# One-pass relative terms, denser output layers and a re-plumbed start in a windowed-attention, attention and expert kernel

**Trace summary.** The page is one execution under the profiler, slowest core; times in us unless marked ns, Lnnn a source line. Parts: engine busy times, 40 slices in busy tenths (PEclk is TensorE's granted clock), DMA queues, the critical chain, the costliest instruction groups (busy, mean ns, idle before and its releaser), DMA issues.

```text
span 900.5 us, 15570 instructions
## 1 busy us (share of the span) xinstructions
PE 775.0 (86%) x5670; PEld 677.1 (75%) x5670; DVE 457.3 (51%) x1114; ACT 334.8 (37%) x724; POOL 135.1 (15%) x241
## 2 busy tenths in 40 slices
PE   5359989989988998998899899886868899999990
PEld 3347867877877886887688688675757899999990
DVE  3172465675765767356576756655354422222223
ACT  5103134443442442334145244233336344444430
POOL 5000000001201111020112102102121321212210
PEclk9965789998997997589699799869989799999996
DMA  7890762102102111010211120073832111111116
GB/s 223 215 223 10 168 160 80 38 18 75 55 23 70 46 37 56 25 52 20 72 46 36 36 75 25 28 211 98 256 80 83 55 41 41 46 41 40 42 36 218
DMA packets 56032, 72.16 MB, mean 80 GB/s; under 512 B 6371, under 2 KB 45119, under 8 KB 55703
## 3 DMA queue, kind: packets, MB, share of 16 engines
q1 hardware_dynamic: 52550, 64.17, 26.2%
q0 software_dynamic: 3408, 7.02, 2.3%
HBM read 27.26 MB, written 23.17 MB: 56 GB/s over the span
## 4 chain that ended last, share of the span: by engine, by line
PE 72%; DVE 16%; issue 3%; SPq 2%; DMA 2%; ACT 2%; POOL 2%; DVEq 0%; ACTq 0%; POOLq 0%
PE ps L2070 8%; PE ps L1727 7%; PE ps L1728 6%; PE ps L1769 6%; PE ps L2053 6%; PE ps L2054 6%; PE ps L1912 3%; PE ps L1813 3%; PE ps L1885 3%; DVE max_rows_a L1212 3%; PE ps L1851 3%; PE ps L1936 3%; PE ps L1837 3%; DVE den L1232 3%; PE ps L1732 2%
## 5 line engine op out<-in xcount | busy, mean ns | idle before, releaser
L2053 PE MATMUL ps<-rows_t,w_tile 97*128 97x128 f32 x468 | 91.1, 276 | 2.1 <-DVE rows_t L1442 2.1
L2054 PE MATMUL ps<-rows_t,w_tile 96*128 96x128 f32 x468 | 90.5, 274 | 0.0
L2070 PE MATMUL ps<-w_exp,hid_t 128*128 x468 | 85.0, 333 | 1.9 <-DVE y_out L1450 1.4
L1274 DVE TENSOR_REDUCE max_b<-ps 128x3 f32<-128x384 f32 x96 | 48.9, 550 | 68.7 <-PE ps L1953 67.4
L1769 PE MATMUL ps<-s_q,rel_w 128*128 128x96 f32 x512 | 80.3, 319 | 2.1 <-DMA s_q<-staged_a 1.1
L1433 DVE COPY w_tile<-w_exp 96x768 f32 x39 | 21.7, 556 | 114.6 <-PE ps L2054 112.9
L2070 PEld LDWEIGHTS ps<-w_exp,hid_t 128*128 128x128 f32 x468 | 76.9, 194 | 3.4 <-issue 3.3
L1769 PEld LDWEIGHTS ps<-s_q,rel_w 128*128 128x128 f32 x512 | 73.8, 207 | 3.1 <-DMA s_q<-staged_a 1.7
L839 ACT ACTIVATE probs_a<-ps 98x392 f32<-98x392 f32 x96 | 47.9, 499 | 75.2 <-PE ps L1840 72.9
L2053 PEld LDWEIGHTS ps<-rows_t,w_tile 97*128 97x128 f32 x468 | 72.9, 191 | 3.0 <-DVE rows_t L1442 3.0
L2054 PEld LDWEIGHTS ps<-rows_t,w_tile 96*128 96x128 f32 x468 | 71.0, 191 | 0.0
(11 more groups left out here) (224 smaller groups left out, 1676.0 us busy)
## 6 DMA issues: line engine op xcount, KB each, us to landing
xs_dram<-blank SPq DMA_DIRECT2D x32, 388.0 KB, 8.9
w_exp<-in_e_w SPq DMA_DIRECT2D x16, 576.0 KB
ks_a<-staged_a SPq DMA_DIRECT2D x32, 192.0 KB, 3.4
qs_b<-staged_b SPq DMA_DIRECT2D x32, 192.0 KB, 3.0
ks_b<-staged_b SPq DMA_DIRECT2D x32, 192.0 KB, 3.2
tile_x<-xs_dram SPq DMA_DIRECT2D x39, 97.0 KB, 1.9
w_exp<-y_dram SPq DMA_DIRECT2D x8, 384.0 KB, 5.8
rel_w<-in_rel_tables SPq DMA_DIRECT2D x1, 1792.0 KB, 9.6
```

Source lines behind the costliest of these rows:

```text
L1274: ins = dv.tensor_reduce(max_b3[:, h, :], BANK_C[:, h % 3, 0:384].rearrange("p (a k) -> p a k", a=3), AX.X, ALU.max, negate=True).then_inc ...
L2053: pe.matmul(dst, w1_tile[t % 2][:, 0, cols], rows_t[t % 2][:, 0, :], start=True, stop=False)
L2054: ins = pe.matmul(dst, w1_tile[t % 2][0:DC, 1, cols], rows_t[t % 2][0:DC, 1, :], start=False, stop=True)
L2070: ins = pe.matmul(TILE_Y[:, 0:D], hid_t[t % 2][:, f, :], w_exp[:, bass.ds(e, 1), 2 * MLP + f * D:2 * MLP + (f + 1) * D].rearrange("p e d - ...
```

**Timings so far.**

| | before |
|---|---|
| time, median of 3 runs (us) | 903.49 (895.8 to 913.22) |
| span of the profiled execution (us) | 900.5 |
| TensorE, matmul busy | 775.0 us, 86% |
| TensorE, weight load busy | 677.1 us, 75% |
| VectorE busy | 457.3 us, 51% |
| ScalarE busy | 334.8 us, 37% |
| GpSimd busy | 135.1 us, 15% |
| DMA | 72.16 MB, of it 12.4 MB blank rows (32 x 388 KB) |
| chain that ended last | TensorE 72%, VectorE 16%, issue 3%, DMA and its queue 4% |

**Reference program.**

```python
# layer 1: attention in 14x14 windows, 12 heads of 16 channels, then an MLP
attn = einsum('bqc,bkc->bqk', q * scale, k)
rel_h = einsum('bhwc,hkc->bhwk', r_q, rel_pos_h[coords])      # the relative terms
rel_w = einsum('bhwc,wkc->bhwk', r_q, rel_pos_w[coords])
attn = softmax(attn + rel_h[:, :, :, :, None] + rel_w[:, :, :, None, :])
x = shortcut + (attn @ v) @ proj_w + proj_b                  # an output layer
x = x + gelu(layer_norm(x) @ fc1_w + fc1_b) @ fc2_w + fc2_b
# layer 2: causal attention, 12 heads, 256 tokens to an image
x = x + attention(layer_norm(x)) @ lin_w.T + lin_b           # an output layer
# layer 3: 8 experts, each token goes to its best 2
x = x + sum over the 2 of gate_e * (gelu(ln(x) @ w1[e] + b1[e]) @ w2[e] + b2[e])
```

**Patch.**

- **Relative terms.** The query rows and the tables become fp32r (one pass). High and low parts of both are laid in the slot's 64 rows, so that one product holds high x high, high x low and low x high. A subtraction on VectorE makes the low queries; eight transfers instead of two place the rows. The tables are rounded on the chip once.
- **Window attention's normalising** goes the way of the causal attention's: transpose 32x32 blocks, a reciprocal of 8 sums to a partition, multiply, transpose back. The values' products write pixel order themselves, so that the 60 outer columns become products of 28 and of 32.
- **Output layers** add two blocks of rows instead of three: the first two groups of heads share one.
- **Start.** The key rows come by five transfers (2.2 MB) in place of four copies on ScalarE and VectorE. The padding keys are worked out in place, without the trip through DRAM. Loads are split and ordered by first use; memsets move behind the first norm.
- **Blank rows** are no longer filled in ahead (32 transfers): eight indirect transfers on GpSimd write those behind each expert's last row, near the end.
- Norms are cut into statistics and application, with other VectorE work between. Loops replace unrolled lists, with the same order of pieces.

```diff
-            rel_w = sb("rel_w", [P, 2 * WS, P])
+            rel_w = sb("rel_w", [P, 2 * WS, P], F32R)
-            s_q = sb("s_q", [P, PAIRS, TOK])
+            s_q = sb("s_q", [P, PAIRS, TOK], F32R)
...
             def queries_in_a(i):
-                for e in range(2):
-                    sp.dma_start(s_q[SLOT * e:SLOT * e + HD, :, :], staged_a[:, e, :]).then_inc(q_in_a, 16)
+                for part, ready, staged in ((0, qh_a, 0), (1, ql_a, 6)):
+                    sp.wait_ge(ready, i + 1)
+                    for e in range(2):
+                        for twice in range(2):
+                            first = SLOT * e + REL * twice + HD * part
+                            sp.dma_start(s_q[first:first + HD, :, :].bitcast(F32), staged_a[:, staged + e, :]
+                                         ).then_inc(q_in_a, 16)
...
             def values_a(g):
-                for k in range(2):
-                    ...
-                        ins = pe.matmul(BANK_Z[r:r + 32, WIN:TOK], v_a[:, 2 + k, h, :],
-                                        probs_a[:, slot // 2 % 3, slot % 2, 2 * WIN + k * OUT:2 * WIN + (k + 1) * OUT],
+                for piece, at, n in ((whole[:, 0:WS, WS:S], 0, EDGE), (whole[:, WS:S, :], EDGE, OUT - EDGE)):
+                    for k in range(2):
+                        ...
+                            ins = pe.matmul(piece[r:r + 32], v_a[:, 2 + k, h, :],
+                                            probs_a[:, slot // 2 % 3, slot % 2, first:first + n],
...
             def normalise_a(g):
-                    dv.stream_shuffle(den[:, :], src, [HD] * 32).then_inc(dn_a, 1)
-                    dv.reciprocal(den[:, :], den[:, :]).then_inc(rc_a, 1)
-                    for dst, val, d in zip(window_pieces(...), win_order(...), win_order(...)):
-                        ins = dv.tensor_tensor(dst[:, 0], val[:, 0], d[:, 0], ALU.mult)
+                    dv.transpose(o_heads_a[:, :], BANK_Z[:, 0:TOK]).then_inc(dn_a, 1)
+                    dv.reciprocal(sums_a[:, :], blocks[:, :, HD]).then_inc(rc_a, 1)
+                    dv.tensor_tensor(dst, blocks[:, :, 0:n], sums_a[:, :].unsqueeze(2).to_broadcast(...), ALU.mult)
+                    if g:
+                        dv.transpose(o_a[:, g - 1, :], (pack_a if g == 1 else o_heads_a)[:, :]).then_inc(ot_a, 1)
...
             def output(bank, o, w, done, first, last):
-                    for g in range(GROUPS):          # 3
+                    for g in range(PACKS):           # 2
...
+            def tables_low(i):                       # VectorE, once; tables_high on ScalarE likewise
+                    dv.wait_ge(rel_in, REL_IN)
+                    for s in (0, SLOT):
+                        for to, cols, raw in table_blocks(s, rows):
+                            ins = dv.tensor_copy(rel_tmp[rows, to].bitcast(F32R), raw)
+                        for to, cols, raw in table_blocks(s, rows):
+                            ins = dv.tensor_tensor(rel_w[rows, to, cols], raw, rel_tmp[rows, to], ALU.subtract)
...
+            def key_rows(i):                         # SyncE, once
+                    for dst, src in row_loads:       # 5 transfers
+                        sp.dma_start(dst, src).then_inc(rows_in, 16)
...
+            def blank_ends(i):                       # GpSimd, in the last step
+                for e in range(NE):
+                    gp.indirect_dma_start(out=xs_dram, out_offset=...(ap=blank_at[:, e:e + 1], axis=0),
+                                          in_=blank[:, :], in_offset=None).then_inc(blanked, 16)
```

More of the change, by code:

```diff
@@ L153, in layers @@
         most = sb("most", [P, NE])
-        first = sb("first", [P, 2 * NE - 1])
-        jump = sb("jump", [P, 2 * NE - 1])
+        first = sb("first", [P, 2 * NE])
+        jump = sb("jump", [P, 2 * NE])
         tile_f = sb("tile_f", [P, NTILE])
@@ L212, in layers, with table_blocks @@
             "p (s t d) -> p s t d", s=2, t=NT)
[L214 to L219, removed]
+        masks_in = probs_b[:, :, :, :].rearrange("p r e n -> p (r e n)")[:, 0:4 * P]
+        mask_pixels = o_a[0:SLOT - MAXROW - 1, 0, :]
+        scratch = hid[:, :, :].rearrange("p f n -> p (f n)")
+        v_bias, rel_tmp = scratch[:, 0:D], scratch[:, D:D + 2 * WS * WS].rearrange("p (t k) -> p t k", k=WS)
+        slot_rows = scratch[0:SLOT - REL, D + 2 * WS * WS:D + 2 * WS * WS + KEYS + TOK]
+        raw_rows = probs_b[:, :, :, :].rearrange("p r e n -> p (r e n)")
+        raw_a, raw_b = (raw_rows[0:DC + 1, at:at + 4 * D].rearrange("p (c f) -> p c f", c=2) for at in (4 * P, 4 * P + 4 * D))
+        rel_raw = probs_a[:, :, :, :].rearrange("p r e n -> p (r e n)").rearrange("p (t m) -> p t m", m=P)
+        rel_rest = raw_rows[:, 0:4 * P].rearrange("p (t m) -> p t m", m=P)
+        def table_blocks(s, rows):
+            h, w = slice(s + REL, s + REL + WS), slice(s + REL + WS, s + REL + 2 * WS)
+            return tuple((slice(to, to + n), cols, raw[rows, at:at + n, cols]) for to, n, cols, raw, at in (
+                (0, WS, h, rel_raw, 0), (WS, 24 - WS, w, rel_raw, WS), (24, 2 * WS - 24, w, rel_rest, 0)))
         BANK_A = ps[0][:, 0:2, :]
@@ L312, in rows_and_bias @@
             return (dst[0:DC], src[0:DC]), (dst[DC:DC + 1], src[DC:DC + 1])
[L314 to L326, removed]
+        def each_slot(dst, src, n):
+            return tuple((dst[r + REL:r + SLOT, :, :].bitcast(F32), src[0:SLOT - REL, 0:n].unsqueeze(1).to_broadcast(
+                [SLOT - REL, HEADS, n])) for r in (0, SLOT))
@@ new lines, in layers, with four @@
+        ident_loads = ((ident[:, :], a["ident"]), (norms[:, :], a["norms"]))
+        first_loads = (*rows_and_bias(raw_a, a["w_qkv_a"][:, :, 0:2 * D]),
+                       *rows_and_bias(w_qkv_a[:, :, 2 * D:3 * D], a["w_qkv_a"][:, :, 2 * D:3 * D]))
+        def four(src):
+            return src.unsqueeze(0).to_broadcast([4, *src.shape])
+        rel_loads = tuple((dst[s:s + SLOT], four(a["rel_tables"][s:s + HD, at])) for dst, at in (
+            (rel_raw, slice(0, 24)), (rel_rest, slice(24, 2 * WS))) for s in (0, SLOT))
@@ new lines, in layers @@
+        mid_loads = ((slot_rows[:, 0:KEYS], a["slot_rows"][REL:SLOT]), (mask_pixels, a["slot_rows_q"][MAXROW + 1:SLOT]),
+                     (v_bias, a["v_bias"]),
+                     *((pad_keys[r:r + REL:2, :].rearrange("p (h e) -> p h e", e=2),
+                        a["k_bias"].rearrange("(h c) e -> c h e", c=HD)) for r in (0, 1, SLOT, SLOT + 1)))
+        row_loads = ((qs_a[MAXROW + 1:SLOT, :, :].bitcast(F32), slot_rows[0:SLOT - MAXROW - 1, KEYS:KEYS + TOK].unsqueeze(
+                          1).to_broadcast([SLOT - MAXROW - 1, HEADS, TOK])),
+                     *each_slot(ks_a, slot_rows, KEYS), *each_slot(ks_b, slot_rows, TOK))
@@ new lines, in by_packs @@
+        def by_packs(dst, src):
+            first = [(r, 0, r, r // SLOT) for r in range(0, P, REL)]
+            second = [(r + HD, 0, r, 2 * (r < SLOT)) for r in range(0, P, REL)]
+            third = [(0, 1, 0, 1), (REL, 1, REL, 1), (SLOT, 1, SLOT, 2), (SLOT + REL, 1, SLOT + REL, 2)]
+            return [(dst[r:r + HD, pack], src[at:at + HD, g]) for r, pack, at, g in first + second + third] + [
+                (dst[r + HD:r + REL, 1], src[r + HD:r + REL, 0]) for r in range(0, P, REL)]
+        mlp_loads = (*by_packs(w_out_a, a["w_out_a"]), (w_fc1[:, :, :], a["w_fc1"]), (b_fc1[:, :], a["b_fc1"]),
+                     (w_fc2[:, :, :], a["w_fc2"]), (b_fc2[:, :], a["b_fc2"][:, 0:D]))
@@ L333, in layers @@
-        FILLS = NE * REGION // 4
-        def key_rows(r, n):
-            return slot_rows[r:r + SLOT - REL, 0:n].unsqueeze(1).to_broadcast([SLOT - REL, HEADS, n])
+        IDENT_IN, FIRST_IN, REL_IN, MID_IN, ROWS_IN, MLP_IN, LATE_IN, ROUTE_IN = (16 * len(loads) for loads in (
+            ident_loads, first_loads, rel_loads, mid_loads, row_loads, mlp_loads, late_loads, route_loads))
         block = ctx.enter_context(nc.Block("attention"))
@@ L361, in _ @@
[L361 to L377, removed]
@@ L379, in queries_in_a @@
-            def queries_in_a(i):
-                sp.wait_ge(qh_a, i + 1)
-                if i == 0:
-                    sp.wait_ge(rel_in, REL_IN)
-                for e in range(2):
-                    sp.dma_start(s_q[SLOT * e:SLOT * e + HD, :, :], staged_a[:, e, :]).then_inc(q_in_a, 16)
+            sp.wait_ge(fixed, 1)
+            for dst, src in mid_loads:
+                sp.dma_start(dst, src).then_inc(mid_in, 16)
+            def key_rows(i):
+                if i == 0:
+                    sp.wait_ge(rows_set, 1)
+                    sp.wait_ge(rows_clear, 1)
+                    sp.wait_ge(rel_set, 4)
+                    for dst, src in row_loads:
+                        sp.dma_start(dst, src).then_inc(rows_in, 16)
@@ new lines, in mlp_weights, with late_weights, route_weights @@
+            def mlp_weights(i):
+                if i == 0:
+                    sp.wait_ge(values_set, 2)
+                    for dst, src in mlp_loads:
```

(170 more changed lines are left out.)

708 lines of the change are left out of this document (194 added, 514 removed).

**Effect.** New time over old: 1.033, so slower.

The changed kernel takes 928.5 us (median of 4 runs, 924.6 to 933.79); the kernel before, run beside it, took 899.65 us. The ratio is 1.033, with a 95% interval of 1.025 to 1.041: 3% slower. The profiled execution spans 932.0 us, the one of before 900.5 us.

The account below looks back on a forecast made before the run. The prediction took TensorE to bound the kernel from the second step on (86% busy, 72% of the chain of waits). Its terms, 25 + 13 - 10 + 8 + 13 = 49 us less, gave 854 us, range 832 to 878.

Parts of the forecast that it names:

- The relative terms: Window attention's relative products on TensorE: 314 to 200 ns each, 29 us less over 256, about 25 us on the path.
- Output layers and outer values: TensorE products: both output layers drop a third of their records, 13 us less; outer values double theirs, about 10 us more.
- VectorE loses 24 reciprocals, is off the path for most of this, and gives 8 us: VectorE: 42.1 us of reciprocals go; 8 us gained from TensorE's waits for maxima and output rows.
- Relative terms could begin near 25 us and the first maxima at 41 us: Start: queries issued before weights; key rows and table rounding then hold the first maxima to about 41 us, 13 us less.
- Eight blank scatters fit beside a tile's 7 us: Experts, about 610 us to the end: eight scatters at 0.96 us each fit beside a tile's 7 us; products kept.
- The rival that the prediction named: Uncovered VectorE waits and a stretched start leave TensorE waiting where it worked: about 892 us; within 2% 0.08, slower 0.03.
- the forecast 49 us: Whole kernel: the sum of the prediction's terms, 25 + 13 - 10 + 8 + 13 us, giving 854 us.

**Why the prediction was wrong.**

The kernel became 3% slower, 928.5 us against 899.65 us, where 854 us were forecast. The savings of work in the products that were changed came nearly as forecast; what moved around them cost more. The main cause is the new order of the norms on VectorE: with the old order alone put back the kernel took 898.99 us, 0.998 of the time before (0.991 to 1.005), against 1.033 with the new one. The slow start comes close behind it: with two of its loads re-formed and nothing else the kernel took 899.35 us, a ratio of 1.005 (0.999 to 1.012). The intervals overlap, so that the first is the larger of the two is not settled.

- **The relative terms: right as work, with the saving somewhat too small.** The prediction took 200 ns for a one-pass product instead of 314 ns. 256 products took 44.3 us, 173 ns each: 36 us of TensorE's busy time saved, 29 us forecast. No run shows by itself how much of it fell on the path, for which the prediction took 25 us.
- **Output layers and outer values: right within a few us.** The two output layers fell from 39.3 to 29.5 us (13 us forecast, 10 measured); the outer values rose from 11.1 to 17.1 us (10 us forecast, 6 measured).
- **"VectorE loses 24 reciprocals, is off the path for most of this, and gives 8 us": the step that failed most.** The reciprocals did fall from 42.1 to 4.9 us. But the prediction read the change of VectorE's list only by what it removes, and gave the cutting of the norms into two pieces no term at all. The diff also put the routing norm's application behind the MLP's last addition and the causal attention's norm behind the choice of experts and a reduction of maxima. These stand on the path at each step's edge: the causal attention's normed rows started 7.0 us behind the addition, against 2.7 us in the kernel before and with the old order put back. TensorE waited 25.4 us for them, against 6.8 us before and 8.5 us with the old order, and 9.2 us more for the routing's normed rows, for which it did not wait in either of the others. With the old order the seven steps between the end of the first and of the last image's MLP took 492.3 us instead of 525.0 us: 19.6 us of that is TensorE's idle time, and 13.2 us its busy time on the same products, at a granted clock of 0.88 to 0.90 instead of 0.81 to 0.88 over the first six of them. At the head of one such step TensorE was busy 2.3 of the first 7.7 us and its clock in the following 17 us was 0.70; with the old order it was busy 4.9 of 7.7 us, and 0.74 in the following 14 us. The page "TensorE: Matmul & The Clock Gate" of the Trainium skill says in Part 1 that the clock is low by default and that activity releases it; these rows agree in direction. That the waits lowered the clock is argued, not shown.
- **"Relative terms could begin near 25 us and the first maxima at 41 us": failed, by 22 us.** Where 13 us less were forecast, the first maxima began 8.7 us later than before. The prediction counted the issue of transfers and their bytes, at the rate of the kernel before, and missed the form of one load. With the same bytes in transfers of 128 rows, and the padding keys in one transfer, the relative terms began at 24.6 us and the first maxima at 38.5 us instead of 63.4 us, and the kernel took 899.35 us. The forecast of 41 us was right for that kernel, with the key rows as the limit, if by less than 1 us. The Trainium skill, "DMA: Bandwidth & Descriptors", section Rules for kernel authors, states that an outermost dimension of c copies confines a transfer to at most c engines; the share of 0.26 agrees. The padding keys' 4-byte elements, which the chain of waits named first, made no difference when mended alone (922.0 us, a ratio of 1.032 against 1.033; first maxima at 63.6 us). With the tables mended and the small elements left it was not tried.
- **"Eight blank scatters fit beside a tile's 7 us": failed.** A tile takes about 4.85 us where the granted clock is full (0.99 to 1.00), and the eight do not lie one beside each tile but all ahead of tile 2's store, 10.2 us together. TensorE then waited 7.1 us for the rows of a later tile, where the prediction counted nothing. With one scatter behind each of eight stores the wait fell to 0.5 us and the median to 915.5 us; the size is uncertain, since the intervals of the ratios (1.019 to 1.034, and 1.025 to 1.041) overlap. The stretch from the last image's MLP to the end was still 269.2 us then, against 260.0 us before; that rest stays open.
- **The rival that the prediction named**, shorter products that uncover waits for VectorE's additions and maxima while key rows and small loads stretch the start, came nearer with its 892 us, but mostly through other waits than it named. Those for the window attention's maxima did not grow (12.3 us before, 10.2 us after). Those for the causal attention's output rows rose from 5.0 to 10.8 us and those for its row of maxima from 2.7 to 9.3 us, and none of the edits took them away; which part of the change raised them was not tried. The start did stretch, but by the tables.

With all four edits (the old order of norms, the scatters spread, the padding keys in one transfer, the tables in transfers of 128 rows) the kernel took 863.36 us, 0.964 of the time before (0.950 to 0.978). So about 33 us of the forecast 49 us were there, 20 to 45 us by the interval, and the three losses together hid them. The three can be had apart from the one-pass terms: none of them is needed for it. For the two loads the host lays the rows out ahead of the launch, which the measured time does not hold.

**What to carry to other kernels.**

Read a diff of an in-order engine's list for what now stands between a result and the piece that another engine waits for, not only for what it adds and removes; here a few short pieces at a step's edge cost about as much (3.5 points of the ratio) as the whole change gained once its losses were taken out (3.6 points). When the chain of waits names one slow transfer, look for others that were under way at the same time and end near it, since mending the named one alone may move nothing. A few scatters in one block ahead of a queue's next store stall a loop that runs on that store's completion; spread one behind each store, they left a wait of 0.5 us instead of 7.1 us here.

**What was not expected of the hardware.**

While four transfers whose outermost dimension is four copies were under way, the transfer queue moved 63 to 78 GB/s between 10 and 30 us (at a DMA share of 0.26 to 0.32), against 161 to 199 GB/s when the same bytes were loaded by 128 rows: a factor of two to three. In that time the issue of small ones behind them on the same queue took 3 to 6 us each at first. With the padding keys in one transfer it was 3.87 us for a load of 3 KB and 6.25 us for that transfer itself, against 0.40 and 0.42 us once the form of the tables' loads was changed too.
